# A fused transformer block on one core: the image embedding split into three products, and a new order of the first projections

## The chip, the cores and the metric

One NeuronCore of a Trainium2 chip runs the whole kernel. The metric is the time of one execution on the device in microseconds, as the median of several runs; lower is better. Inputs lie in HBM and the result goes back there.

## The reference, cut to what matters

Eight items, each with 64 image tokens and 128 text tokens of width 256. The image tokens come from patches of 768 values through one matrix; then follow a layer norm, three projections (value, key, query), each with a batch norm over all 1536 tokens and a sigmoid, an attention that is linear in the tokens, a residual, and a feed-forward part with ternary weights.

```python
patches = patches.reshape(b, -1, p * p * c)          # 8 x 64 x 768
h = jnp.einsum('bnf,fh->bnh', patches, W)            # 768 -> 256
h = jnp.concatenate([h, txt], axis=1)                # 64 image + 128 text tokens
x = _layernorm(h)
def _branch(x, W, gamma, beta):                      # for v, k and q
    hf = jnp.einsum('bnd,ed->bne', x, W).reshape(B * N, D)
    hn = (hf - mean(hf, 0)) * rsqrt(var(hf, 0) + BN_EPS) * gamma + beta
    return jax.nn.sigmoid(4.0 * (hn - V_TH))
vv = einsum('bhnd,bhne->bhde', v_h, v_h)
out = einsum('bhnd,bhde->bhne', heads(q * k) * scale, vv)
h = h + out @ Wp.T + bp
h = h + ffn(_layernorm(h))                           # ternary 256 -> 1024, gelu, norm, ternary 1024 -> 256
```

Everything is asked in 32-bit floats.

## The kernel before, in words

The kernel is written engine by engine: each of TensorE (PE), VectorE (DVE), ScalarE (ACT), GpSimd (POOL) and SyncE (SP) has its own list of instructions that it runs in the order written, and semaphores tie the lists together. The 1536 tokens are 12 tiles of 128, in three groups of four tiles: group 0 is the image, groups 1 and 2 are text. They are always taken in the order `first` = 1, `second` = 2, `image` = 0.

Products of full precision are made in two ways. A product of plain fp32 operands goes to TensorE as it stands. Otherwise an operand is split: ScalarE copies it to a `hi` part of type fp32r, VectorE subtracts that from the original to get a `lo` part, and three fp32r products (hi by hi, hi by lo, lo by hi) are summed in PSUM.

The head, which the change touches, runs like this. SP loads, in this order, image chunks 0, 1 and 2 (each `embed[:, f, :]`, 128 partitions by 512 token columns and 256 weight columns), text group `first`, chunk 3, text group `second`, chunk 4, the identity, chunk 5, the value weights, the key and query weights, and the rest. TensorE makes warm-up products, then `embed_chunk(f)` (L615) for f = 0 to 4 in fp32, four products of 128x256 a chunk into banks 0 to 3. Meanwhile VectorE takes the statistics of the two text groups (`norm_statistics`, L1008), GpSimd the inverse root (`norm_rsqrt`, L891); ScalarE normalises text group `first` into `xn` (L807, after GpSimd has made an offset for it), VectorE text group `second` (`normalise`, L1023).

A group of `xn` is then turned by TensorE (`xnT_group`, eight 128x128 transposes into two banks, one for each half k of the features), split by ScalarE (`xT_hi`, L748) and by VectorE (`xT_lo`, L1037), which reads the bank once more. Then it is multiplied with the weights (`qkv` and `qkv_lows_last`, six products of 128x512 for a half c of the outputs of one of V, K, Q and one group).

Eight PSUM banks are handed on by a fixed list (`bank_uses`, L55), which the change leaves as it is. Before the first product into a bank, `claim` (L426) makes TensorE wait until the previous holder was read; for a bank with transposes that is the `xT_lo` of that bank:

```python
            if kind == "xnT":
                k, group = at
                return xT_lo_ready, DIM_CHUNKS * order.index(group) + k + 1
```

The list gives bank 4 first to the transposes k = 0 of group `first` and then to the product V, c = 0, group `first`.

TensorE's order in the head before: chunks 0 to 4, transposes of `first`, chunk 5, V0 of `first` (V with c = 0), transposes of `second`, V1 of `first`, V0 of `second`, transposes of `image`, V1 of `second`, V0 and V1 of `image`, then K0 of the three groups, K1, and so on. VectorE's order: statistics of the text, `normalise` of `second`, `w_lo(V)`, `xT_lo` of `first`, statistics of the image out of the embedding's banks, `xT_lo` of `second`, `normalise` of `image` (which waits for ScalarE's copies of the embedding out of PSUM, L816), `w_lo(K)`, batch statistics of V0 `first`, `xT_lo` of `image`, batch statistics of V0 `second` and V1 `first`, then of V0 `image`, after which the batch norm of V0 can be made, then of V1, K0, K1, Q0 and Q1 in turn. ScalarE makes the sigmoids as each batch norm comes ready.

Of the kernel before, what the change touches and what calls it, by code (L numbers as in the profile page):

```python
# [22 lines left out]
P = 128  # L23
# [8 lines left out]
GROUP_TILES = 4  # L32
# [15 lines left out]
STATISTICS_AFTER = (((3,), (4,), (), (5,)), ((6, 7), (8,), (9,), (10,)), ((11,), (), (), ()))  # L48

# [112 lines left out]
def block(  # L162
# [6 lines left out]
    with ExitStack() as ctx:  # L169
        def sem(name):  # L170
            return ctx.enter_context(nc.semaphore(name))
# [5 lines left out]
        def place(name, shape, dt=fp32, at=None):  # L177
            size = int(np.prod(shape[1:])) * floats
            if at is None:
                at = -(-offset[0] // 32) * 32  # L180
                offset[0] = at + size
            return nc.alloc_sbuf_tensor_at(name, shape, dt, offset=at), at, at + size
# [11 lines left out]
        act_qkv, at_qkv, _ = place("act_qkv", [P, 3 * DIM_CHUNKS, TOKENS])  # L194

# [112 lines left out]
        text_minus_mean_ready, text_offset_ready = sem("text_minus_mean_ready"), sem("text_offset_ready")  # L308
        xn_ready, xn2_ready = [sem(f"xn_ready_n{n}") for n in range(GROUPS)], [sem(f"xn2_ready_p{pair}") for pair in range(PAIRS)]
# [115 lines left out]
        def _(pe):  # L425
# [17 lines left out]
            def transpose_xn(k, group):  # L443
                what = ("xnT", k, group)
                bank = claim(what)
                for i, t in enumerate(tiles_of(group)):
                    if k == 0:
                        pe.wait_ge(xn_ready[order.index(group)], i + 1)
                    last = pe.transpose(bank[:, P * i:P * (i + 1)], xn[:, t, P * k:P * (k + 1)], identity)
                last.then_inc(bank_full[BANK[what]], 1)  # L450
# [171 lines left out]

            def xnT_group(group):
                for k in range(DIM_CHUNKS):
                    transpose_xn(k, group)

            first, second, image = order
            for f in range(5):
                embed_chunk(f)
            pe.wait_ge(identity_loaded, 16)  # L630
            xnT_group(first)
            embed_chunk(5)
# [3 lines left out]
            qkv_lows_last(V, 0, second, 1)  # L636
            xnT_group(image)
            qkv(V, 1, second)
            qkv(V, 0, image, lows_ready=DIM_CHUNKS * 2)
            qkv(V, 1, image)  # L640
            pe.wait_ge(w_qkv_lo_ready, 2)
            qkv(K, 0, first)
# [95 lines left out]
        def _(act):  # L738
# [65 lines left out]
            act.wait_ge(text_loaded[0], 16)  # L804
            act.wait_ge(text_offset_ready, 1)
            for i, t in enumerate(tiles_of(first)):
                act.activation(xn[:, t, :], h[:, t, :], ACT.Identity, bias=text_offset[:, i:i + 1],  # L807
                               scale=norm_rstd[:, 0, t:t + 1]).then_inc(xn_ready[0], 1)
            act.wait_ge(w_v_loaded, 16)
            w_hi(V)  # L810
            for k in range(DIM_CHUNKS):
                xT_hi(k, first)
            for t in range(IMAGE_TILES):
                bank = full(("embed", t))
                act.wait_ge(norm_stat, 2 * GROUP_TILES + t + 1)
                act.activation(h[:, t, :], bank[:, 0:DIM], ACT.Copy).then_inc(embed_ready, 1)  # L816
            for k in range(DIM_CHUNKS):
                xT_hi(k, second)
# [67 lines left out]
        def _(pool):  # L886
# [74 lines left out]
            ts = slice(GROUP_TILES * first, GROUP_TILES * (first + 1))  # L961
            pool.wait_ge(norm_moment, GROUP_TILES)
            pool.tensor_scalar(text_minus_mean[:, :], norm_moments[:, 0, ts, 0], -1.0, None, ALU.mult)\
                .then_inc(text_minus_mean_ready, 1)
            norm_rsqrt(1, first)
            pool.wait_ge(text_minus_mean_ready, 1)
            pool.wait_ge(norm_rstd_ready, 1)
            pool.tensor_tensor(text_offset[:, :], text_minus_mean[:, :], norm_rstd[:, 0, ts], ALU.mult)\
                .then_inc(text_offset_ready, 1)
            norm_rsqrt(2, second)  # L970
# [4 lines left out]
            for n in range(GROUPS):  # L975
                pool.wait_ge(xn_ready[n], GROUP_TILES)
# [26 lines left out]
        def _(dve):  # L1003
# [151 lines left out]
            first, second, image = order  # L1155
            dve.wait_ge(text_loaded[0], 16)
# [3 lines left out]
            normalise(1, second)  # L1160
# [178 lines left out]
```

## Time and profile before

| | before |
|---|---|
| runs timed | 128.74, 128.76, 129.38 us; median 128.76 us |
| the profiled execution's own time | 129.3 us |
| its span (first to last instruction) | 127.5 us |
| PE busy | 122.8 us, 96% of the span |
| DVE busy | 100.1 us, 79% |
| ACT busy | 69.6 us, 55% |
| POOL busy | 59.6 us, 47% |
| HBM traffic | 6.80 MB read, 1.57 MB written |

The busy times are unions of an engine's instructions; the ends of PE's products are modelled, so that its share is an upper bound of what it does. The profile's own execution stands 0.5 us above the median of the runs, and its span 1.8 us below its own time.

### The profile page before, as it was taken

What the parts mean: (1) busy time and instruction counts of PE and PEld (TensorE: products, weight loads), DVE (VectorE), ACT (ScalarE), POOL (GpSimd) and SP (SyncE); (2) the same over time, 40 slices, a digit from 0 to 9 for tenths busy, and PEclk for the clock granted to TensorE, in tenths of its full rate; (3) what the DMA queues carried; (4) which work ended last, traced back from release to release, by engine and by line L of the source; (5) the groups of instructions that cost most, each with busy time, mean ns of one, the idle gap of its engine ahead of it and who ended that gap; (6) DMA issues with size and microseconds to landing.
All of it is one profiled execution on the core that took longest, in us unless ns stands there. A gap on an engine that the chain in (4) does not pass through costs nothing.

```text
span 127.5 us, 2535 instructions
## 1 busy us (share of the span) xinstructions
PE 122.8 (96%) x966; PEld 107.4 (84%) x966; DVE 100.1 (79%) x240; ACT 69.6 (55%) x106; POOL 59.6 (47%) x81
## 2 busy tenths in 40 slices
PE   6999999999999999899999999999999999999991
PEld 6888887888788897599977858898899899999990
DVE  0028698998989799968899699998899959995621
ACT  4001949996999460597036658797753556530000
POOL 1004303017580144159237999999899892200000
DMA  4899992011000300000000000000001110112212
GB/s 139 272 408 394 418 406 95 5 47 38 0 0 3 87 0 5 0 0 5 0 0 0 0 0 8 3 0 0 5 0 41 41 41 5 41 41 82 79 50 82
DMA packets 4620, 9.06 MB, mean 71 GB/s; under 512 B 640, under 2 KB 2688, under 8 KB 4352
## 3 DMA queue, kind: packets, MB, share of 16 engines
q1 hardware_dynamic: 4608, 8.90, 19.7%
q8 instruction: 8, 0.13, 0.4%
q14 instruction: 4, 0.03, 0.1%
HBM read 6.80 MB, written 1.57 MB: 66 GB/s over the span
## 4 chain that ended last, share of the span: by engine, by line
PE 49%; DVE 28%; POOL 7%; DMA 6%; issue 4%; ACT 2%; SPq 2%; DVEq 0%; POOLq 0%; ACTq 0%
PE psum L434 18%; PE psum L440 8%; PE psum L583 8%; PE psum L590 8%; DMA h<-text_in 6%; DVE bn_stats L1052 6%; POOL bn_rstd L921 3%; DVE norm_stats L1012 3%; DVE xnT_lo L1037 2%; DVE xn L1026 2%; DVE up_sign L1068 2%; DVE down_sign L1074 2%; PE psum L461 2%; POOL h L928 2%; PE psum L536 1%
## 5 line engine op out<-in xcount | busy, mean ns | idle before, releaser
L434 PE MATMUL psum<-down_sign,gT_hi 128*128 128x256 f32 x96 | 23.6, 286 | 0.0
L434 PE MATMUL psum<-down_sign,gT_lo 128*128 128x256 f32 x96 | 23.3, 283 | 0.0
L798 ACT ACTIVATE gT_hi<-psum,columns 128x512 fp32r<-128x512 f32 x24 | 15.1, 689 | 8.1 <-PE psum L440 8.1
L434 PEld LDWEIGHTS psum<-down_sign,gT_lo 128*128 128x128 f32 x96 | 18.4, 191 | 0.1
L434 PEld LDWEIGHTS psum<-down_sign,gT_hi 128*128 128x128 f32 x96 | 18.3, 191 | 0.1
L1132 DVE SCALAR_TENSOR_TENSOR gT_lo<-psum,columns,gT_hi 128x512 fp32r<-128x512 f32 x24 | 16.8, 743 | 1.6 <-ACT gT_hi L798 1.5
L793 ACT ACTIVATE g<-psum 128x1024 f32<-128x1024 f32 x12 | 12.3, 1026 | 5.6 <-PE psum L590 4.6
L1118 DVE BATCH_NORM_STATS2 g_stats<-g 128x6 f32<-128x512 f32 x24 | 15.2, 673 | 0.0
L766 ACT ACTIVATE act_qkv<-psum,bn_shift,bn_slope 128x512 f32<-128x512 f32 x18 | 12.7, 787 | 4.0 <-DVE bn_shift L1086 4.0
L1012 DVE BATCH_NORM_STATS2 norm_stats<-h 128x6 f32<-128x256 f32 x20 | 7.3, 414 | 9.3 <-DMA h<-text_in 9.2
L583 PE MATMUL psum<-up_sign,x2T_hi 128*128 128x512 f32 x48 | 13.9, 412 | 0.0
L494 PE MATMUL psum<-xnT_hi,w_qkv_hi 128*128 128x512 f32 x32 | 13.1, 409 | 0.0
L590 PE MATMUL psum<-up_sign,x2T_low 128*128 128x512 f32 x48 | 13.0, 392 | 0.0
L494 PE MATMUL psum<-xnT_lo,w_qkv_hi 128*128 128x512 f32 x32 | 12.5, 392 | 0.0
L494 PE MATMUL psum<-xnT_hi,w_qkv_lo 128*128 128x512 f32 x32 | 12.5, 390 | 0.0
L921 POOL TENSOR_TENSOR bn_rstd<-bn_var,minus_half 128x1 f32<-128x1 f32 x6 | 3.7, 614 | 18.5 <-DVE bn_var L1062 18.5
L440 PE MATMUL psum<-squares,g 128*128 128x128 f32 x96 | 12.3, 273 | 0.0
L618 PE MATMUL psum<-embed 128*128 128x256 f32 x48 | 12.1, 414 | 0.0
L1052 DVE BATCH_NORM_STATS2 bn_stats<-psum 128x6 f32<-128x512 f32 x18 | 11.8, 686 | 0.0
L618 PEld LDWEIGHTS psum<-embed 128*128 128x128 f32 x48 | 10.1, 214 | 1.5
L440 PEld LDWEIGHTS psum<-squares,g 128*128 128x128 f32 x96 | 10.9, 140 | 0.4
L590 PEld LDWEIGHTS psum<-up_sign,x2T_low 128*128 128x128 f32 x48 | 9.0, 188 | 2.0
(108 smaller groups left out, 249.9 us busy)
## 6 DMA issues: line engine op xcount, KB each, us to landing
embed<-embed_in SPq DMA_DIRECT2D x6, 384.0 KB, 6.6
out<-h SPq DMA_DIRECT2D x12, 128.0 KB, 1.7
h<-text_in SPq DMA_DIRECT2D x2, 512.0 KB, 7.4
w_up<-w_up_in SPq DMA_DIRECT2D x1, 1024.0 KB, 9.9
w_down<-w_down_in SPq DMA_DIRECT2D x1, 1024.0 KB, 11.9
w_qkv<-w_qkv_in SPq DMA_DIRECT2D x1, 512.0 KB, 8.6
w_qkv<-w_qkv_in SPq DMA_DIRECT2D x1, 256.0 KB, 8.0
w_proj<-w_proj_in SPq DMA_DIRECT2D x1, 256.0 KB, 12.0
```

What stands on the lines that cost most here:

```text
L434: last = pe.matmul(dst, stationary, moving, start=(i == 0), stop=(i == len(pairs) - 1))
L440: last = pe.transpose(bank[:, P * i:P * (i + 1)], source, identity)
L494: last = pe.matmul(bank, stationary, moving, start=(i == 0), stop=(i == len(pairs) - 1))
L583: pe.matmul(bank, x2T_hi[:, k, at], w, start=(k == 0), stop=False)
L590: last = pe.matmul(bank, x2T_low[:, k, at], w, start=False, stop=(k == DIM_CHUNKS - 1))
L618: last = pe.matmul(psum[:, BANK[("embed", t)], 0:DIM], embed[:, f, P * t:P * (t + 1)], embed[:, f, GROUP:GROUP + DIM], start=(f == 0), sto ...
L766: act.activation(act_qkv[:, j, cols(group)], psum[:, BANK[what], :], ACT.Sigmoid, bias=bn_shift[:, j:j + 1], scale=bn_slope[:, j:j + 1])\
L793: act.activation(g[:, GROUP_TILES * (s % 2) + i, :], psum[:, bank:bank + 2, :], ACT.Gelu)\
L798: act.activation(gT_hi[s % 2][:, c, :], full(("gT", c, order[s])), ACT.Copy, scale=ln_w[:, c:c + 1])\
L1052: dve.bn_stats(bn_stats[:, j, 6 * group:6 * (group + 1)], full(("qkv", m, c, group)))\
L1118: dve.bn_stats(g_stats[:, t, half, :], g[:, GROUP_TILES * (s % 2) + i, 512 * half:512 * (half + 1)])\
L1132: dve.scalar_tensor_tensor(gT_lo[s % 2][:, c, :], psum[:, BANK[what], :], ln_w[:, c:c + 1], gT_hi[s % 2][:, c, :].bitcast(fp32), ALU.mult, ...
```

## The change

Three parts, all in the head. (1) Chunks 1 and 2 of the image embedding no longer go to TensorE as fp32: ScalarE copies each to `embed_hi`, VectorE subtracts to `embed_lo` (both 128x768), and TensorE makes twelve fp32r products of 128x256 a chunk in place of four fp32 ones. (2) Text group `first` is normalised by VectorE; of group `second`, two tiles by ScalarE and two by GpSimd. ScalarE now copies the embedding out of PSUM after its `xT_hi` of `second`, and not ahead of it. (3) TensorE's order: chunk 5 comes ahead of the transposes of `first`; V1 of `second` comes ahead of the transposes of `image`; K0 of `first` comes ahead of V0 of `image`.

```diff
+SPLIT_CHUNKS = (1, 2)
...
+        embed_hi, _, after = place("embed_hi", [P, len(SPLIT_CHUNKS), GROUP + DIM], fp32r, at_qkv)
+        embed_lo, _, _ = place("embed_lo", [P, len(SPLIT_CHUNKS), GROUP + DIM], fp32r, after)
...
@@ tensor: transpose_xn
                     if k == 0:
-                        pe.wait_ge(xn_ready[order.index(group)], i + 1)
+                        if group == order[1] and i >= 2:
+                            pe.wait_ge(xn_pool_ready, i - 1)
+                        else:
+                            pe.wait_ge(xn_ready[order.index(group)], i + 1)
@@ tensor
+            def embed_split(j):
+
+                pe.wait_ge(embed_hi_ready, j + 1)
+                hi, lo = embed_hi[:, j, :], embed_lo[:, j, :]
+                for t in range(IMAGE_TILES):
+                    pe.matmul(psum[:, BANK[("embed", t)], 0:DIM], hi[:, P * t:P * (t + 1)], hi[:, GROUP:GROUP + DIM],
+                              start=False, stop=False)
+                pe.wait_ge(embed_lo_ready, j + 1)
+                for t in range(IMAGE_TILES):
+                    dst, at = psum[:, BANK[("embed", t)], 0:DIM], slice(P * t, P * (t + 1))
+                    pe.matmul(dst, hi[:, at], lo[:, GROUP:GROUP + DIM], start=False, stop=False)
+                    pe.matmul(dst, lo[:, at], hi[:, GROUP:GROUP + DIM], start=False, stop=False)
...
-            for f in range(5):
+            embed_chunk(0)
+            embed_split(0)
+            embed_split(1)
+            for f in range(3, PATCH_CHUNKS):
                 embed_chunk(f)
             pe.wait_ge(identity_loaded, 16)
             xnT_group(first)
-            embed_chunk(5)
             qkv_lows_last(V, 0, first, 0)
             xnT_group(second)
             qkv(V, 1, first)
             qkv_lows_last(V, 0, second, 1)
+            qkv(V, 1, second)
             xnT_group(image)
-            qkv(V, 1, second)
+            pe.wait_ge(w_qkv_lo_ready, 2)
+            qkv(K, 0, first)
             qkv(V, 0, image, lows_ready=DIM_CHUNKS * 2)
             qkv(V, 1, image)
-            pe.wait_ge(w_qkv_lo_ready, 2)
-            qkv(K, 0, first)
             qkv(K, 0, second)
@@ scalar
-            act.wait_ge(text_loaded[0], 16)
-            act.wait_ge(text_offset_ready, 1)
-            for i, t in enumerate(tiles_of(first)):
-                act.activation(xn[:, t, :], h[:, t, :], ACT.Identity, bias=text_offset[:, i:i + 1],
-                               scale=norm_rstd[:, 0, t:t + 1]).then_inc(xn_ready[0], 1)
+            for j, f in enumerate(SPLIT_CHUNKS):
+                act.wait_ge(embed_loaded[f], 16)
+                act.activation(embed_hi[:, j, :], embed[:, f, :], ACT.Copy).then_inc(embed_hi_ready, 1)
             act.wait_ge(w_v_loaded, 16)
             w_hi(V)
             for k in range(DIM_CHUNKS):
                 xT_hi(k, first)
+            act.wait_ge(text_loaded[1], 16)
+            act.wait_ge(text_offset_ready, 1)
+            for i, t in enumerate(tiles_of(second)[0:2]):
+                act.activation(xn[:, t, :], h[:, t, :], ACT.Identity, bias=text_offset[:, i:i + 1],
+                               scale=norm_rstd[:, 0, t:t + 1]).then_inc(xn_ready[1], 1)
+            for k in range(DIM_CHUNKS):
+                xT_hi(k, second)
             for t in range(IMAGE_TILES):
                 bank = full(("embed", t))
                 act.wait_ge(norm_stat, 2 * GROUP_TILES + t + 1)
                 act.activation(h[:, t, :], bank[:, 0:DIM], ACT.Copy).then_inc(embed_ready, 1)
-            for k in range(DIM_CHUNKS):
-                xT_hi(k, second)
             act.wait_ge(w_kq_loaded, 16)
@@ gpsimd
-            ts = slice(GROUP_TILES * first, GROUP_TILES * (first + 1))
-            pool.wait_ge(norm_moment, GROUP_TILES)
+            ts = slice(GROUP_TILES * second, GROUP_TILES * (second + 1))
+            norm_rsqrt(1, first)
+            pool.wait_ge(norm_moment, 2 * GROUP_TILES)
             pool.tensor_scalar(text_minus_mean[:, :], norm_moments[:, 0, ts, 0], -1.0, None, ALU.mult)\
                 .then_inc(text_minus_mean_ready, 1)
-            norm_rsqrt(1, first)
+            norm_rsqrt(2, second)
             pool.wait_ge(text_minus_mean_ready, 1)
-            pool.wait_ge(norm_rstd_ready, 1)
+            pool.wait_ge(norm_rstd_ready, 2)
             pool.tensor_tensor(text_offset[:, :], text_minus_mean[:, :], norm_rstd[:, 0, ts], ALU.mult)\
                 .then_inc(text_offset_ready, 1)
-            norm_rsqrt(2, second)
+            pool.wait_ge(text_loaded[1], 16)
+            for t in tiles_of(second)[2:4]:
+                pool.tensor_scalar(xn[:, t, :], h[:, t, :], norm_moments[:, 0, t, 0:1], norm_rstd[:, 0, t:t + 1],
+                                   ALU.subtract, ALU.mult).then_inc(xn_pool_ready, 1)
             norm_rsqrt(3, image)
@@ vector
+            for j, f in enumerate(SPLIT_CHUNKS):
+                dve.wait_ge(embed_hi_ready, j + 1)
+                dve.tensor_tensor(embed_lo[:, j, :], embed[:, f, :], embed_hi[:, j, :].bitcast(fp32), ALU.subtract)\
+                    .then_inc(embed_lo_ready, 1)
             dve.wait_ge(text_loaded[0], 16)
             norm_statistics(0, 0, tiles_of(first))
             dve.wait_ge(text_loaded[1], 16)
             norm_statistics(0, GROUP_TILES, tiles_of(second))
-            normalise(1, second)
+            normalise(0, first)
```

## Rows read from the trace of the kernel before

**Rows 1.** The page, part 1: busy time, share of the span, instructions.

```profile
PE 122.8 (96%) x966; PEld 107.4 (84%) x966; DVE 100.1 (79%) x240; ACT 69.6 (55%) x106; POOL 59.6 (47%) x81
```

**Rows 2.** The chain that ended last: start us, us, what.

```profile
20.83 1.37 DVE xn L1026 x4
...
34.16 0.56 POOL bn_rstd L921
34.74 0.16 DVE bn_slope L1081
...
53.23 0.22 DVE bn_shift L1086
...
113.29 11.52 PE psum L434 x96
```

**Rows 3.** DVE's timeline in the head.

```profile
8.84 1.40 DVE L1012 BATCH_NORM_STATS2 norm_stats<-h 128x6 f32<-128x256 f32 x4 [8.84 <-DMA h<-text_in]
...
12.82 0.17 DVE L1020 TENSOR_SCALAR norm_var<-norm_moments 128x4 f32<-128x4 f32 x1
...
19.63 1.29 DVE L1037 TENSOR_TENSOR xnT_lo<-psum,xnT_hi 128x512 fp32r<-128x512 f32 x2 [0.52 <-ACT xnT_hi L748]
...
23.33 1.27 DVE L1037 TENSOR_TENSOR xnT_lo<-psum,xnT_hi 128x512 fp32r<-128x512 f32 x2
```

**Rows 4.** PE's timeline in the head: start us, us, engine line op, shapes.

```profile
15.11 1.89 PE L618 MATMUL psum<-embed 128*128 128x256 f32 x8
16.76 0.73 PE L472 MATMUL psum<-xnT_hi,w_qkv_hi 128*128 128x512 f32 x2
...
18.25 1.04 PE L449 MATMUL psum<-squares,xn 128*128 128x128 f32 x8
...
21.90 1.13 PE L449 MATMUL psum<-squares,xn 128*128 128x128 f32 x8
22.78 0.47 PE L494 MATMUL psum<-xnT_hi,w_qkv_hi 128*128 128x512 f32 x1
...
24.25 0.40 PE L494 MATMUL psum<-xnT_hi,w_qkv_hi 128*128 128x512 f32 x1
```

**Rows 5.** The waits of PE's weight loads: who waited, for whom, us, times, longest.

```profile
PEld psum L472 <- DVE xnT_lo L1037: 0.2, 1, 0.2
```

**Rows 6.** PE's timeline in two narrow stretches of the embedding.

```profile
4.16 2.77 PE L618 MATMUL psum<-embed 128*128 128x256 f32 x6
...
6.72 7.66 PE L618 MATMUL psum<-embed 128*128 128x256 f32 x34
```

**Rows 7.** ACT's timeline in the head; idle time before, and who ended it, in brackets.

```profile
14.88 1.08 ACT L748 ACTIVATE xnT_hi<-psum 128x512 fp32r<-128x512 f32 x2
17.73 1.38 ACT L816 ACTIVATE h<-psum 128x256 f32<-128x256 f32 x4 [1.77 <-DVE norm_stats L1012]
...
20.48 1.92 ACT L822 ACTIVATE up_abs<-w_up 128x2048 f32<-128x2048 f32 x1
```

**Rows 8.** Loads of chunks 2 and 5: issue on SP, then KB and us to landing.

```profile
1.63 0.42 SPq L386 DMA_DIRECT2D embed<-embed_in  x1
...
embed<-embed_in SPq DMA_DIRECT2D x1, 384.0 KB, 5.9
...
5.33 0.71 SPq L386 DMA_DIRECT2D embed<-embed_in  x1
...
embed<-embed_in SPq DMA_DIRECT2D x1, 384.0 KB, 8.0
```

**Rows 9.** POOL and DVE timelines: inverse roots, tile normalisation, and a collision.

```profile
13.07 1.01 POOL L894 TENSOR_TENSOR norm_rstd<-norm_var,minus_half 128x4 f32<-128x4 f32 x1 [0.79 <-DVE norm_var L1020]
...
29.38 0.93 POOL L921 TENSOR_TENSOR bn_rstd<-bn_var,minus_half 128x1 f32<-128x1 f32 x1 [1.67 <-DVE bn_var L1062]
...
30.34 0.69 DVE L1081 TENSOR_TENSOR bn_slope<-bn_rstd,bn_gain 128x1 f32<-128x1 f32 x1 [0.45 <-POOL bn_rstd L921]
...
68.39 2.45 POOL L916 TENSOR_SCALAR xn<-h,norm_moments,norm_rstd 128x256 f32<-128x256 f32 x2
```

More of the change, by code:

```diff
@@ L308, in block @@
         text_minus_mean_ready, text_offset_ready = sem("text_minus_mean_ready"), sem("text_offset_ready")
+        embed_hi_ready, embed_lo_ready = sem("embed_hi_ready"), sem("embed_lo_ready")
+        xn_pool_ready = sem("xn_pool_ready")
         xn_ready, xn2_ready = [sem(f"xn_ready_n{n}") for n in range(GROUPS)], [sem(f"xn2_ready_p{pair}") for pair in range(PAIRS)]
@@ L975, in _ @@
             for n in range(GROUPS):
-                pool.wait_ge(xn_ready[n], GROUP_TILES)
+                pool.wait_ge(xn_ready[n], 2 if n == 1 else GROUP_TILES)
+            pool.wait_ge(xn_pool_ready, 2)
             add_bias(range(0, 4))
```

## The prediction

> **What bounds the kernel now.** The page first: PE is busy 96% of the span, DVE 79% [rows 1]. That invites the reading "TensorE is the bound, so fewer TensorE cycles are a gain", and the next view, the chain that ended last, corrects it. From 20.8 us, where the image is normalised (L1026), to 53.2 us, where the last batch norm is ready (L1086), the chain runs through DVE, with GpSimd's inverse roots in between (34.16 DVE waits for L921, 34.74 it goes on) and once some of its bias additions, which stand ahead of such a root; only behind that does it go over to PE, up to the last 96 products from 113.3 us [rows 2]. In that middle part DVE mostly finds TensorE's banks ready and takes them in its fixed order. So the question for a change in the head is not how soon TensorE has done its products, but when DVE reaches two points: `normalise` of the image (20.83) and `xT_lo` of the image (23.33) [rows 2, 3]. What comes later there comes out later at the end, one for one, as everything behind it on DVE is back to back or waits for a root that DVE itself has started.
>
> The timeline of PE then shows what the order of the head is for. Chunk 5 stands at 15.11, behind the transposes of `first`; V0 of `first` follows at 16.76, the transposes of `second` at 18.25, those of `image` at 21.90, V1 of `second` at 22.78 and V0 of `image` at 24.25 [rows 4]. The waits of the weight loads show what V0 of `first` was held by: 0.2 us for DVE's `xT_lo`, not for ScalarE's `hi` [rows 5]. That is the bank: V0 of `first` goes into bank 4, which the transposes k = 0 of the same group hold until `xT_lo` has read it. Chunk 5 is the work that hid this round trip.
>
> **The embedding.** The first six products of chunk 0 come 0.43 us apart, the later ones 0.216 apart [rows 6] (six steps from 4.16 to 6.72; 34 products span 7.66, the eight of chunk 5 1.89 [rows 4], and (7.66 - 1.89) / 26 is 0.222 with one slow step among them, 0.216 without). That is half the pace, as of the lower of TensorE's two levels (1.2 and 2.4 GHz), after nothing but warm-up products; both kernels have it alike. Chunks 1 to 4 end ahead of the transposes, 0.89 before 15.11, at 14.22 (the eight transposes of a group take 0.88, 21.90 to 22.78 [rows 4]); 32 products back from there chunk 1 starts at 7.3.
> A chunk in fp32 is 8 x 0.216 = 1.73. In three fp32r products it is 12 x 0.12 = 1.44: 11.52 us for 96 products of 128x256 with the same types [rows 2]. The two chunks save 0.6 together.
> Their copies are new. ScalarE's `hi` of 768 columns: 512 take about 0.6 (two in 1.08), 2048 take 1.92 [rows 7], so 0.8. DVE's `lo`: 512 take 0.7 (two in 1.29) [rows 3], so 0.95. Chunk 1's are done long before 7.3. Chunk 2 lands at 1.63 + 5.9 = 7.5 [rows 8], `hi` at 8.4, `lo` at 9.4. TensorE: split 0 from 7.3 to 8.75, hi by hi of split 1 to 9.2, a pause of 0.2 for `lo`, the other eight to 10.4; chunks 3 to 5 in 5.2, to 15.6. Chunk 5 lands at 13.3 [rows 8], before its turn at 13.9. Bounds: no copy later than TensorE gives 10.2, 0.2 earlier; at the prices of 2048 and twice 512 (1.92 and 1.4) `lo` is there at 10.8 and chunk 3 starts at 11.8, 1.4 later. The floor of all is chunk 5's landing, 13.3 + 1.73 = 15.05, 0.55 earlier than I take.
> The two `lo` also sit ahead of the text's statistics on DVE, which began at 8.84 as the text landed and had their second variance at 12.82 [rows 3]. They start at about 9.3 now. The second group's statistics still waited for their own text in between, and this gap swallows nearly all of the 0.5. Nothing is charged. On ScalarE, only `w_hi(V)` is queued behind the two copies, which waits for its weights longer; on DVE, `normalise` of `first` needs only the root of the first group and is done by 14.4, and TensorE wants it at 15.6. SP's loads stay as they are.
>
> **The round trip that loses its cover.** Transposes of `first` run from 15.6 to 16.5, so TensorE is 0.25 ahead of 16.76, with the same work behind it. But V0 of `first` can start only when bank 4 was read: half the transposes with their tail 0.65, `hi` 0.6, `lo` 0.7, hand-overs 0.05, so 2.0 behind 15.6, at 17.6 to 17.65. TensorE pauses for 1.1 us, and V0 of `first` is 0.9 late instead of 0.25 early. The transposes of `second` follow at 19.15 in place of 18.25.
>
> **The second text group.** GpSimd has the second root at about 14.1 as before (13.07 + 1.01 [rows 9]), makes the offset, and needs 2.45 for its two tiles (68.39, the same operation and shape [rows 9]): 17.1. ScalarE makes its two in the pause behind `hi` of `first`, by 18.4. Both are hidden, as the transposes come at 19.15; the cover is 2.0 and 0.75, and what goes beyond it would be paid in full. Behind GpSimd's tiles stands the image's root, which is not asked for before 20.
>
> **The image.** ScalarE makes `hi` of `second` from 19.8 to 20.8 and only then the four copies (1.38 [rows 7]), to 22.2; `normalise` of the image starts there, 1.35 later than 20.83. It is done at 23.5, and still not what ends last: V1 of `second` now stands ahead of the transposes. Those come 0.9 late by the pause and 1.4 more by this product (22.78 to 24.25, less its slow first step [rows 4]), at 24.2. Bank full at 24.85 (ScalarE is out of the copies, the K weights and `up_abs`, 1.92 [rows 7], by 24.7), `hi` at 25.45, so `xT_lo` of the image at 25.45 in place of 23.33: 2.1 later. DVE would be there at 22.2 + 2.5 = 24.7 and idles for 0.75.
> K0 of `first` fills TensorE meanwhile; V0 of `image` starts at 24.2 + 0.88 + 1.4 = 26.45 in place of 24.25, 2.2 later and in step with DVE. K0 being early gains nothing: DVE takes K0 behind V1.
>
> **The sum.** 0.9 (pause) + 1.4 (V1 of `second`) - 0.2 (slack ahead of `xT_lo` before, and rounding) = 2.1 us. The profiled execution took 129.3 with a span of 127.5; that makes 131.4 and 129.6. The median of the runs, 128.76, lies 0.5 under that execution, so I predict 130.9.
>
> **The port of DVE and GpSimd.** The trace has a collision: at 29.38 a root takes 0.93 where another takes 0.56, and at 30.34 a DVE operation on one column takes 0.69 where another takes 0.16, each with the other engine at work in SBUF [rows 2, 9]. In the new head GpSimd's tiles (14.6 to 17.1) lie beside `w_lo(V)` (from 14.8), an operation with two SBUF inputs. By the rows it grows by 0.5, from 0.7 to 1.2, and is done ahead of `xT_lo` at 16.9: nothing.
> The Trainium skill ("SBUF — State Buffer", Terms) says that the port pair these two engines share is locked for a whole instruction and the loser blocks. By that, `w_lo(V)` could be held to the end of both tiles; the rows agree in kind, not in such a length.
>
> **The rivals.**
> (a) The forecast, slower by 2.1. Its own range goes from +1.55 (the floor by chunk 5's landing) to +3.5 (the dearest copies, 1.4 more), 130.3 to 132.3. Chance 0.62.
> (b) The port is held for both tiles: `w_lo(V)` from 17.1 to 17.8, so `xT_lo` of `first` starts 0.85 later: +2.95, 131.7. For it, the collision [rows 2, 9]; against it, that these cost 0.4 and 0.5, not 2. Chance 0.08.
> (c) The shift pulls that collision apart, which lies on the chain: 0.37 + 0.53 come back, +1.2, 130.0. Against it, both sides start from the same DVE events and move together. Chance 0.12.
> (d) TensorE is the bound after all (96% [rows 1]): then the 0.6 saved in the two chunks comes out, 128.2, faster. It decides if `xT_lo` of the image starts before 23.33; against it stand bank 4 [rows 5] and V1 of `second`, either of which is larger. Chance 0.06.
> (e) The delay is real but waits further on swallow it, 128.8. Against it, up to 53.2 the chain has only DVE and what DVE itself sets off on GpSimd [rows 2]. Chance 0.07.
> (f) In the new pause TensorE falls to its lower level: the 18 products from V0 of `first` to V0 of `second` would go at half the pace; at 0.23 each now (six in 1.4) that is 4.1 us more on top of the 2.1, 135. The trace has no pause of 1.1 us in mid-run to judge by. Chance 0.05.
>
> **The numbers.** Slower by over 0.5%, which is about what runs of this kernel can tell from no change: (a), (b), (c) and (f), 0.87. Within 0.5%: (e), 0.07. Faster: (d), 0.06. The range leaves out (d), (e) and (f), 0.18, and takes in (a), (b) and (c): 129.7 to 132.3.
>
> **What would show it.** Right: a pause of PE of about 1.1 us ahead of V0 of `first`, ended by `xT_lo`; transposes of `image` near 24.2; `xT_lo` of the image near 25.4 with DVE idle ahead of it, ended by ScalarE; the last `bn_shift` of the chain near 55.3. Wrong: the embedding's last product later than 16 or earlier than 15; `xT_lo` of the image within 1 us of 23.3; or a `bn_shift` at the end of the chain that is less late than that `xT_lo`.

## The result, and the profile after

The changed kernel takes 131.15 us (median of 5 runs, 130.98 to 131.7), the kernel before 128.85 us (5 runs, 128.74 to 129.38). The ratio is 1.0173, with a 95% interval of 1.0148 to 1.0199: slower by 2.3 us. The profiled execution has a time of its own of 131.55 us and a span of 129.8 us, 2.25 and 2.3 us above those of before. Forecast were 130.9, 131.4 and 129.6.

The page (the line answers to [rows 1]) shows TensorE and ScalarE as busy as before. VectorE has 2.1 us more, its two `lo` copies of 0.96, and GpSimd 2.6, its two tiles:

```profile
PE 123.0 (95%) x974; PEld 107.3 (83%) x974; DVE 102.2 (79%) x242; ACT 70.2 (54%) x106; POOL 62.2 (48%) x83
```

TensorE has no more work than before while the kernel is 2.3 us longer, so the loss lies in what it waits for and in the order of its work. The chain that ended last says where (start, duration, what; it answers to [rows 2]):

```profile
1.63 6.04 DMA embed<-embed_in
7.69 0.85 ACT embed_hi L831
8.57 0.97 DVE embed_lo L1191
...
10.80 5.19 PE psum L628 x24
15.99 0.45 PE psum L459 x4
16.46 0.60 ACT xnT_hi L773
17.09 0.70 DVE xnT_lo L1070
...
17.84 0.72 PE psum L482 x2
...
24.48 0.45 PE psum L459 x4
24.95 0.61 ACT xnT_hi L773
...
25.58 1.29 DVE xnT_lo L1070 x2
...
55.47 0.22 DVE bn_shift L1119
...
115.55 11.52 PE psum L441 x96
```

In the kernel before, the same chain has no TensorE work at all ahead of `xT_lo` of the image. It starts with the landing of text group `second` (at 11.07) and goes on through VectorE, GpSimd's root and ScalarE:

```profile
3.04 8.03 DMA h<-text_in
...
14.12 1.38 DVE xn L1026 x4
15.50 0.60 DVE w_qkv_lo L1032
16.10 1.20 DVE xnT_lo L1037 x2
...
19.11 0.50 ACT xnT_hi L748
```

So the change has put TensorE on the path, and two steps stand in it that the chain of before did not have. The first is TensorE's wait for the round trip at 16.46 and 17.09: its transposes, ScalarE's `hi`, VectorE's `lo`, and only then V0 of `first`. The second is TensorE itself ahead of the image's transposes: from 17.84 to 24.48 it works without a stop, with one product (V1 of `second`) more than before in that stretch. From `xT_lo` of the image on, everything is late by the same amount: `xT_lo` 25.58 against 23.33, the last `bn_shift` 55.47 against 53.23, the last 96 products 115.55 against 113.29, which is 2.25, 2.24 and 2.26.

TensorE's timeline in the head (start, duration, engine, line, operation, count; in brackets the idle time before and who ended it) answers to [rows 4]:

```profile
4.16 3.38 PE L628 MATMUL psum<-embed 128*128 128x256 f32 x8
7.19 0.82 PE L638 MATMUL psum<-embed_hi 128*128 128x256 f32 x4
...
8.80 0.64 PE L638 MATMUL psum<-embed_hi 128*128 128x256 f32 x4
9.58 0.39 PE L643 MATMUL psum<-embed_lo,embed_hi 128*128 128x256 f32 x1
...
10.64 5.35 PE L628 MATMUL psum<-embed 128*128 128x256 f32 x24
15.83 1.04 PE L459 MATMUL psum<-squares,xn 128*128 128x128 f32 x8
17.84 0.72 PE L482 MATMUL psum<-xnT_hi,w_qkv_hi 128*128 128x512 f32 x2 [0.97 <-DVE xnT_lo L1070]
...
19.33 1.04 PE L459 MATMUL psum<-squares,xn 128*128 128x128 f32 x8
...
24.32 1.03 PE L459 MATMUL psum<-squares,xn 128*128 128x128 f32 x8
```

The pause ahead of V0 of `first` stands there in brackets, 0.97 us and ended by VectorE's `xT_lo`, where before chunk 5 filled it. The waits of the weight loads (engine, tile, line, whom they waited for: us, times, longest) show the same, where [rows 5] had 0.2:

```profile
PEld psum L482 <- DVE xnT_lo L1070: 1.2, 1, 1.2
PEld psum L504 <- ACT act_qkv L791: 1.2, 1, 1.2
```

The second of them was not foreseen: K0 of the image goes into the bank that V0 of `first` held, and waits for that sigmoid. By then VectorE is far behind TensorE, so nobody waits for K0.

ScalarE's timeline answers to [rows 7]: behind the two new copies to `embed_hi` stand its two tiles of `second` (L839), and the copies of the embedding (L846) now come behind `hi` of `second`, with `up_abs` (L850) behind them.

```profile
17.43 1.09 ACT L839 ACTIVATE xn<-h,text_offset,norm_rstd 128x256 f32<-128x256 f32 x2
...
20.94 1.22 ACT L846 ACTIVATE h<-psum 128x256 f32<-128x256 f32 x4
22.51 1.96 ACT L850 ACTIVATE up_abs<-w_up 128x2048 f32<-128x2048 f32 x1
24.95 1.09 ACT L773 ACTIVATE xnT_hi<-psum 128x512 fp32r<-128x512 f32 x2 [0.40 <-PE psum L459]
```

VectorE's timeline answers to [rows 3]; the last two lines lie at the batch norm of V1 (V with c = 1):

```profile
14.92 0.93 DVE L1065 TENSOR_TENSOR w_qkv_lo<-w_qkv,w_qkv_hi 128x512 fp32r<-128x512 f32 x1 [0.52 <-ACT w_qkv_hi L770]
...
22.19 1.38 DVE L1059 TENSOR_SCALAR xn<-h,norm_moments,norm_rstd 128x256 f32<-128x256 f32 x4 [0.31 <-ACT h L846]
...
25.58 1.29 DVE L1070 TENSOR_TENSOR xnT_lo<-psum,xnT_hi 128x512 fp32r<-128x512 f32 x2 [0.80 <-ACT xnT_hi L773]
...
32.60 0.69 DVE L1114 TENSOR_TENSOR bn_slope<-bn_rstd,bn_gain 128x1 f32<-128x1 f32 x1 [0.45 <-POOL bn_rstd L949]
...
33.40 0.59 DVE L1119 SCALAR_TENSOR_TENSOR bn_shift<-bn_moments,bn_minus_slope,bn_offset 128x1 f32<-128x1 f32 x1
```

VectorE idles for 0.80 us ahead of `xT_lo` of the image and is set off by ScalarE: it is no longer VectorE that is late there, as it was before, but what feeds it. GpSimd's timeline (it answers to [rows 9]) has the two tiles done at 17.18 and the collision at the batch norm of V1 as it was:

```profile
14.76 2.42 POOL L1001 TENSOR_SCALAR xn<-h,norm_moments,norm_rstd 128x256 f32<-128x256 f32 x2
...
31.64 0.93 POOL L949 TENSOR_TENSOR bn_rstd<-bn_var,minus_half 128x1 f32<-128x1 f32 x1 [1.66 <-DVE bn_var L1095]
```

### The profile page after: what moved, and what is told of

Its sections match the earlier page's. It is cut to its first block, busy times and chain, and to the rows that moved or that the text cites. A ratio compares the mean times of both kernels' runs of the same rounds, so it can differ in the third digit from the quotient of the medians.

```text
span 129.8 us, 2555 instructions
## 1 busy us (share of the span) xinstructions
PE 123.0 (95%) x974; PEld 107.3 (83%) x974; DVE 102.2 (79%) x242; ACT 70.2 (54%) x106; POOL 62.2 (48%) x83
## 4 chain that ended last, share of the span: by engine, by line
PE 59%; DVE 22%; POOL 6%; DMA 5%; issue 3%; ACT 2%; SPq 1%; POOLq 0%; DVEq 0%
PE psum L441 18%; PE psum L447 8%; PE psum L593 8%; PE psum L600 8%; DVE bn_stats L1085 6%; DMA embed<-embed_in 5%; PE psum L628 4%; POOL bn_rstd L949 3%; PE psum L504 2%; DVE up_sign L1101 2%; DVE down_sign L1107 2%; PE psum L471 2%; POOL h L956 2%; DVE xnT_lo L1070 2%; PE psum L459 1%
## 5 line engine op out<-in xcount | busy, mean ns | idle before, releaser
L441 PEld LDWEIGHTS psum<-down_sign,gT_lo 128*128 128x128 f32 x96 | 18.4, 191 | 0.1
L1173 DVE SCALAR_TENSOR_TENSOR h<-psum,g_rstd,h 128x256 f32<-128x256 f32 x12 | 5.7, 473 | 6.2 <-PE psum L441 6.2
L944 POOL TENSOR_SCALAR xn<-h,norm_moments,norm_rstd 128x256 f32<-128x256 f32 x8 | 9.7, 1223 | 0.4
L922 POOL TENSOR_TENSOR norm_rstd<-norm_var,minus_half 128x4 f32<-128x4 f32 x3 | 3.3, 1090 | 13.6 <-DVE norm_var L1053 13.6
```

The lines of the kernel that those rows point to most:

```text
L441: last = pe.matmul(dst, stationary, moving, start=(i == 0), stop=(i == len(pairs) - 1))
L944: pool.tensor_scalar(xn[:, t, :], h[:, t, :], norm_moments[:, 1, t, 0:1], norm_rstd[:, 1, t:t + 1], ALU.subtract, ALU.mult).then_inc(xn2_r ...
```

## The experiments

Twelve kernels were run, each timed against the kernel before on the same chip. Differences to the changed kernel are taken between medians. The kernel before itself had medians between 128.85 and 129.07 beside them, and by the ratios the same differences come out up to 0.25 us otherwise (experiment 7: 0.3 in place of 0.5). The start of the head scatters from one execution to the next (last section), so beside the medians two stretches inside each profile are used, behind that start: from the transposes of `first` to `xT_lo` of the image (column A), and from there to the last `bn_shift` (column B).

| kernel | median, us | ratio to before, 95% | A | B |
|---|---|---|---|---|
| before | 128.85 | | 9.11 | 29.90 |
| changed | 131.15 | 1.0173 (1.0148 to 1.0199) | 9.75 | 29.89 |
| changed, no split chunks | 131.16 | 1.0164 (1.0140 to 1.0187) | 9.75 | 29.95 |
| changed, chunk 5 back | 129.86 | 1.0057 (1.0035 to 1.0078) | 10.29 | 29.94 |
| changed, V1 and K0 back | 130.63 | 1.0121 (1.0099 to 1.0144) | 9.25 | 29.91 |
| the same and copies back | 129.94 | 1.0070 (1.0045 to 1.0095) | 8.59 | 29.91 |
| the same and another bank | 130.07 | 1.0097 (1.0062 to 1.0132) | 8.60 | 29.90 |
| changed, another bank | 130.76 | 1.0150 (1.0122 to 1.0178) | 9.31 | 29.93 |
| changed, bias later | 130.62 | 1.0151 (1.0125 to 1.0178) | 9.79 | 29.57 |
| parts 1 and 2 alone | 128.52 | 0.9976 (0.9959 to 0.9992) | 9.07 | 29.91 |
| parts 1 and 2, bias later | 128.22 | 0.9948 (0.9928 to 0.9967) | 8.97 | 29.54 |
| part 2 alone | 128.72 | 0.9987 (0.9964 to 1.0010) | 8.96 | 29.88 |
| part 1 alone | 129.30 | 1.0031 (1.0007 to 1.0055) | 9.68 | 29.91 |
| before, bias later | 128.39 | 0.9968 (0.9944 to 0.9992) | 9.40 | 29.54 |

In the orders with chunk 5 behind the transposes of `first`, A holds chunk 5 (1.7 to 1.9 us) too; it is compared only among kernels with the same place of chunk 5, and by more than some 0.3 us there, since the same order gave 9.11 before and 9.40 with the bias later. With chunk 5 ahead of the transposes it is steadier: 9.75, 9.75 and 9.79 in the three kernels that differ only elsewhere. Column B is the main finding: it is 29.9 us in every kernel whose bias additions stand where they did, wherever `xT_lo` of the image came to lie between 22.2 and 25.6 us. It also settles the place of K0 of `first`, which no run moved by itself: K0 stands behind the transposes of the image in either order, and B is 29.89 with K0 ahead of V0 of `image` and 29.91 with it behind V1 (experiment 3).

In the headings below, "the orders as before" take in ScalarE's copies of the embedding ahead of `hi` of `second`, which the list of the change has under part 2.

**1. The split chunks taken out.** Theory: the pause and V1 make the loss, and the split gives almost nothing.

```diff
-            embed_chunk(0)
-            embed_split(0)
-            embed_split(1)
-            for f in range(3, PATCH_CHUNKS):
+            for f in range(PATCH_CHUNKS):
                 embed_chunk(f)
```

(the `hi` and `lo` copies go as well)

> The changed kernel with its first part undone: chunks 1 and 2 go to TensorE in fp32 again, no hi and lo copies of them. Theory (the split saves almost nothing, as the changed kernel's own timeline has chunk 3 at 10.64 us, held by the lo of chunk 2, where 16 fp32 products of 0.216 from 7.31 end at 10.77): transposes of the first group 0.1 us later, the whole 0.1 us slower than the changed kernel, about 131.25. Rival (the split is worth the 0.6 us that TensorE's product count says): 0.6 us slower, about 131.75.

Measured 131.16, where the changed kernel took 131.15. TensorE's timeline:

```profile
4.16 11.90 PE L628 MATMUL psum<-embed 128*128 128x256 f32 x48
15.89 1.04 PE L459 MATMUL psum<-squares,xn 128*128 128x128 f32 x8
```

The transposes behind these 48 fp32 instructions (two to a product) start at 15.89, 0.06 us behind those of the changed kernel. The part has no effect on the changed kernel that these runs can tell; the rival that gave it 0.6 us falls. What the split does to the embedding differs by execution: in the ten profiles that have it, from the first split product to chunk 3 takes 3.06 to 4.77 us, where sixteen fp32 instructions take 3.46. In eight of the ten, chunk 3 starts 1.1 us behind the end of chunk 2's `lo`, so chunk 2's landing and its two copies set it; at best, with that landing at 6.56 or 6.65, 0.4 us is saved.

**2. Chunk 5 back behind the transposes of `first`.** Theory: the pause goes.

```diff
-            for f in range(3, PATCH_CHUNKS):
+            for f in range(3, PATCH_CHUNKS - 1):
                 embed_chunk(f)
             pe.wait_ge(identity_loaded, 16)
             xnT_group(first)
+            embed_chunk(5)
             qkv_lows_last(V, 0, first, 0)
```

> The changed kernel with chunk 5 behind the transposes of the first group again, all else as changed. Theory (the round trip of bank 4, transposes to hi to lo to V0, lost its cover): V0 of the first group starts near 16.6 us in place of 17.84, everything behind it keeps that lead, 1.2 us faster than the changed kernel, about 129.95, still slower than before by the rest. Rival (TensorE's pause is idle time that costs nothing, the order behind it sets the time): no change, 131.15.

Measured 129.86, 1.3 us less. TensorE's timeline shows chunk 5 in the gap and V0 of `first` without a wait. (This profile's embedding also ran ahead, chunk 3 at 10.08 and not 10.64, so its times lie about 0.6 early; what is gone is the pause.)

```profile
13.53 1.07 PE L459 MATMUL psum<-squares,xn 128*128 128x128 f32 x8
14.44 1.89 PE L628 MATMUL psum<-embed 128*128 128x256 f32 x8
15.98 0.80 PE L482 MATMUL psum<-xnT_hi,w_qkv_hi 128*128 128x512 f32 x2
```

**3. V1 of `second` and K0 of `first` back.** Two readings of the sum: each term by itself (V1's 1.4 comes back), or a path that the next one takes over at once.

```diff
-            qkv(V, 1, second)
             xnT_group(image)
-            pe.wait_ge(w_qkv_lo_ready, 2)
-            qkv(K, 0, first)
+            qkv(V, 1, second)
             qkv(V, 0, image, lows_ready=DIM_CHUNKS * 2)
             qkv(V, 1, image)
+            pe.wait_ge(w_qkv_lo_ready, 2)
+            qkv(K, 0, first)
```

> The changed kernel with V1 of the second group back behind the transposes of the image, and K0 of the first group back behind V1 of the image. Theory as a path (what is late next counts): the transposes of the image now wait for DVE's normalised tiles to 23.6 us, and ScalarE is in up_abs until 24.55, so xT_lo of the image starts at 25.2 in place of 25.58: 0.4 us faster, about 130.75. Rival, the sum of the forecast taken at its word (V1 ahead of the transposes costs 1.4 by itself): 1.4 us faster, about 129.75.

Measured 130.63, 0.5 us less, not 1.4. ScalarE's timeline and then VectorE's say why:

```profile
22.06 1.95 ACT L850 ACTIVATE up_abs<-w_up 128x2048 f32<-128x2048 f32 x1
23.95 1.12 ACT L773 ACTIVATE xnT_hi<-psum 128x512 fp32r<-128x512 f32 x2
```

```profile
21.74 1.38 DVE L1059 TENSOR_SCALAR xn<-h,norm_moments,norm_rstd 128x256 f32<-128x256 f32 x4 [0.31 <-ACT h L846]
...
24.62 1.29 DVE L1070 TENSOR_TENSOR xnT_lo<-psum,xnT_hi 128x512 fp32r<-128x512 f32 x2 [0.29 <-ACT xnT_hi L773]
```

The copies of the embedding come late on ScalarE, `normalise` of the image starts only at 21.74, and `up_abs` behind the copies holds ScalarE to 23.95. The transposes could have come 1.4 us earlier, their inputs and their reader could not.

**4. The same, and ScalarE's copies ahead of `hi` of `second` again.**

```diff
-            for k in range(DIM_CHUNKS):
-                xT_hi(k, second)
             for t in range(IMAGE_TILES):
                 bank = full(("embed", t))
                 act.wait_ge(norm_stat, 2 * GROUP_TILES + t + 1)
                 act.activation(h[:, t, :], bank[:, 0:DIM], ACT.Copy).then_inc(embed_ready, 1)
+            for k in range(DIM_CHUNKS):
+                xT_hi(k, second)
```

> As the kernel with V1 back behind the transposes of the image, and ScalarE copies the embedding out of PSUM ahead of its hi of the second group again. Theory as a path: normalisation of the image starts near 21.9 us, up_abs ends at 23.6, xT_lo of the image starts at 24.4 in place of 25.58: 1.15 us faster than the changed kernel, about 130.0; what is left against before is the pause at bank 4. Rival (ScalarE's order is off the path): as the kernel with V1 back alone, whatever that gives.

Measured 129.94, 1.2 us less than the changed kernel. V1's product is worth its price only together with the place of the copies. With experiment 2, both orders come to 1.3 + 1.2 = 2.5 us.

**5. Another bank for V0 of `first`.** This tests that the pause is the bank and not the data: V0 of `first` goes into bank 6, and bank 4 passes from the transposes of `first` to those of `second`.

```diff
-            use(("xnT", k, group), 4 + 2 * n + k)
+            use(("xnT", k, group), 4 if k == 0 else 5 + 2 * n)
...
-    use(("qkv", V, 0, first), 4)
+    use(("qkv", V, 0, first), 6)
...
-    use(("qkv", V, 0, second), 6)
+    use(("qkv", V, 0, second), 4)
```

> The changed kernel in its changed order, but V0 of the first group goes into bank 6, which nothing holds yet, the k = 0 transposes of the second group into bank 4 behind the first group's, and V0 of the second group into bank 4 behind those. Theory (the pause ahead of V0 is the bank, which is free only when xT_lo has read it): V0 starts on ScalarE's hi near 17.1 us in place of 17.84, but its last two products still want xT_lo, so it ends 0.57 earlier and the whole is 0.55 us faster than the changed kernel, about 130.6. Rival (the pause is the hi copy or the operands, not the bank): no change, 131.15.

Measured 130.76, 0.4 us less; the two intervals overlap, but column A is shorter by 0.44. V0 of `first` starts 1.38 us behind the transposes instead of 2.01, and its wait is now for `hi`, which it needs as an operand, as the waits of the weight loads show:

```profile
PEld psum L482 <- ACT xnT_hi L773: 0.2, 1, 0.2
```

So the bank made up about 0.6 us of the pause. V0 of `first` then takes 1.66 us in place of 1.49, which leaves the 0.44. The rest of the pause is the way through ScalarE, whose `hi` V0 needs; other work, such as chunk 5, can cover it.

**6. Parts 1 and 2 alone, all orders as before.**

```diff
-            for f in range(5):
+            embed_chunk(0)
+            embed_split(0)
+            embed_split(1)
+            for f in range(3, PATCH_CHUNKS - 1):
                 embed_chunk(f)
             pe.wait_ge(identity_loaded, 16)
             xnT_group(first)
             embed_chunk(5)
```

(against the kernel before; part 2 comes with it, but not the late copies)

> The changed kernel with all of TensorE's order and ScalarE's order of the copies as before (chunk 5 behind the transposes of the first group, V1 of the second group and K0 of the first group behind, copies ahead of hi); the split chunks and the shared normalisation stay. Theory (all of the loss is the order, and as paths the two gains of 1.3 and 1.2 add here, because chunk 5 covers the round trip and the copies are through before): 2.5 us faster than the changed kernel, about 128.6, which is 0.3 to 0.5 under the kernel before. Rival (the two parts that stay cost something too, such as DVE's lo copies ahead of the text's statistics): slower than before, about 129.5.

Measured 128.52, 2.6 us less than the changed kernel and 0.24% under before. The whole loss is the new order. Of the 2.6, 1.4 lie between this kernel and that of experiment 4 (129.94), which differ in chunk 5's place alone.

**7. The bias additions later.** The collision at the batch norm of V1, which rival (c) saw pulled apart, did not move. Here VectorE's side of it is taken away:

```diff
+            pool.wait_ge(bn_ready, 2)
             add_bias(range(0, 4))
```

> The changed kernel with one more wait on GpSimd: its first four bias additions start only when the batch norm of V1 is ready, so that they no longer run beside the small DVE operations that make it. Theory (the collision of 0.53 and 0.37 us at bn_slope and bn_shift of V1 lies on the chain; what is late next is GpSimd, whose four additions of 2.8 us now end at 35.9, so that the root of K0 comes at 35.95 in place of 36.41): 0.45 us faster than the changed kernel, about 130.7. Rival (the collision is off the chain or moves to the next DVE operations): no change, 131.15.

Measured 130.62; the interval overlaps that of the changed kernel, but column B shrinks by 0.32, and VectorE's rows at that batch norm are short again, 0.16 for 0.69 and 0.22 for 0.59:

```profile
32.00 0.16 DVE L1115 TENSOR_TENSOR bn_slope<-bn_rstd,bn_gain 128x1 f32<-128x1 f32 x1 [0.45 <-POOL bn_rstd L949]
...
32.27 0.22 DVE L1120 SCALAR_TENSOR_TENSOR bn_shift<-bn_moments,bn_minus_slope,bn_offset 128x1 f32<-128x1 f32 x1
```

The two rows are 0.90 shorter and 0.32 reaches the end, since GpSimd is next, as expected: the root of K0 stands behind the delayed additions and starts 10.48 us behind `xT_lo` of the image, 10.83 in the changed kernel. The root of V1 itself keeps its 0.93 (0.94 here). It runs beside a weight split of VectorE and not beside the additions.

**8. Part 2 alone**, every chunk in fp32 and the orders as before: text group `first` by VectorE, `second` by ScalarE and GpSimd.

```diff
-            normalise(1, second)
+            normalise(0, first)
```

(with ScalarE's and GpSimd's tiles as in the change)

> The kernel before with the second part of the change alone: the first text group normalised by DVE, the second by ScalarE and GpSimd; chunks all in fp32, TensorE's and ScalarE's order as before. Theory (DVE is through with the first group earlier, by about 13.5 us, but TensorE's transposes still come behind chunk 4 at 14.2; what remains is 0.1 us on DVE up to the image): 0.1 under the kernel before, about 128.85, and 0.3 above the kernel with parts 1 and 2. Rival (all of that kernel's 0.4 comes from this part): about 128.5.

Measured 128.72 against 128.96, which the interval (0.9964 to 1.0010) does not tell from nothing. The profiles do show a gain on the chain of before: `xT_lo` of `first` starts 4.55 us behind the second text group's statistics (10.25 to 14.80), in the kernel before 4.92 (11.10 to 16.02). The chain of this kernel starts with the landing of the value weights instead, and `normalise` of a text group no longer stands in it. Whether all of experiment 6's 0.24% is this stays open.

**9. Parts 1 and 2 with the bias later**: the edits of 6 and 7 together.

> The kernel with parts 1 and 2 of the change in the order of before, with the later bias additions as well. Theory (both gains lie on the one chain and add): 0.45 us under the kernel with parts 1 and 2 alone, about 128.15, 0.7 under the kernel before. Rival (the collision moves elsewhere): as that kernel, about 128.6.

Measured 128.22, ratio 0.9948 (0.9928 to 0.9967). This is the lowest median of all, 0.5% under before; its interval overlaps those of experiments 6 and 11.

**10. Part 1 alone.** The copies of chunks 1 and 2 come, the normalisation and the orders stay as before.

```diff
-            for f in range(5):
+            embed_chunk(0)
+            embed_split(0)
+            embed_split(1)
+            for f in range(3, 5):
                 embed_chunk(f)
```

> The kernel before with the first part of the change alone: chunks 1 and 2 in three fp32r products with their hi and lo copies. Theory (DVE's lo of chunk 2 pushes the first group's statistics back by 0.6 us, and here ScalarE's normalisation of that group hangs on them; its last tile comes at 15.0 us, the transposes wait for it though chunk 4 is done at 14.1, and V0 of the first group starts 0.4 later): 0.3 us slower than before, about 129.25. Rival (TensorE's 0.6 us saved come through): 0.4 to 0.6 faster, about 128.4.

Measured 129.30, slower by 0.3% (0.07 to 0.55). TensorE's timeline shows the text group late, with the transposes broken in two, and V0 of `first` 3.13 us behind their start where before had 2.54 (14.22 to 16.76):

```profile
14.00 0.82 PE L456 MATMUL psum<-squares,xn 128*128 128x128 f32 x3
14.99 0.77 PE L456 MATMUL psum<-squares,xn 128*128 128x128 f32 x5 [0.17 <-ACT xn L833]
...
17.13 0.81 PE L479 MATMUL psum<-xnT_hi,w_qkv_hi 128*128 128x512 f32 x2
```

The `lo` copies sit ahead of the text's statistics on VectorE, which start at 9.33 (before: 8.84), and without part 2 ScalarE's four tiles of `first`, from 12.86 (12.38), are then late for TensorE. With part 2 as well this cost does not show (experiment 6).

**11. The kernel before with the bias later**, the edit of 7.

> The kernel before with nothing but the later bias additions on GpSimd. Theory (the collision lies on the chain of the kernel before as well): 0.45 us faster, about 128.5. Rival: no change, 128.95.

Measured 128.39 against 128.96, ratio 0.9968 (0.9944 to 0.9992): the collision costs time in the kernel before too, and one wait takes 0.36 us of it away (column B).

**12. Experiments 4 and 5 together.** Theory: the bank gives its 0.4 once more.

> The changed kernel with V1 of the second group, K0 of the first group and ScalarE's copies as before, and V0 of the first group in bank 6. Chunk 5 stays ahead of the transposes. Theory (the pause and the order behind it lie one after the other on the path, so their gains add): 1.15 and 0.5 us, 1.65 faster than the changed kernel, about 129.45. Rival (with the order mended the pause is no longer on the path): as that kernel without the bank, about 129.9.

Measured 130.07; the theory falls. Column A is 8.60 against 8.59 without the other bank. ScalarE's timeline with the bank:

```profile
19.10 1.38 ACT L844 ACTIVATE h<-psum 128x256 f32<-128x256 f32 x4 [0.29 <-DVE norm_stats L1045]
20.38 1.08 ACT L773 ACTIVATE xnT_hi<-psum 128x512 fp32r<-128x512 f32 x2
```

With the copies ahead of `hi` of `second`, that `hi` waits for the copies, the copies wait for VectorE's statistics of the image, and these stand behind `xT_lo` of `first`. The path from the transposes of `first` then goes through VectorE and ScalarE alone, and how soon TensorE starts V0 of `first` no longer matters. The bank is worth 0.4 only while TensorE's order sets the time. So the expectation of experiment 4, that what it leaves is the pause at bank 4, falls too. What it leaves is chunk 5's place, but by another way: its 1.7 us stand ahead of that path, while A is only 0.48 shorter without it (8.59, against 9.07 in experiment 6).

## Why the prediction was right, and where it was off

- **What bounds the kernel.** Right from the image on. Column B is constant to 0.07 us over eleven kernels, and what `xT_lo` of the image loses appears at the last products: 2.25 there, 2.26 at the end.
- **The embedding.** The step "The two chunks save 0.6 together" was mis-sized. Chunk 3 started at 10.64, not 10.4. The first split began at 7.19, and the two chunks' sixteen fp32 instructions of 0.216 (two to a product) from there would have let chunk 3 start at 10.65: nothing was saved, as experiment 1 says of the time. Chunk 2's landing (7.67), `hi` (0.85) and `lo` (0.97) end at 9.54 and set when the second split can go on; TensorE pauses for them (its fifth product starts 0.78 us behind its first, in the first split 0.66), and the first split itself took 1.61, not 1.44. The single prices were good: 0.8 forecast against 0.84 and 0.85, 0.95 against 0.97. Chunk 1's copies, "done long before 7.3", ended only at 6.99.
- **The round trip.** Right: V0 of `first` at 17.84 (forecast 17.6 to 17.65), its start 2.01 us behind the transposes (2.0), the pause 0.97 to 1.2 by the two views (1.1). Experiment 2 gives 1.3 us back without it. The bank is about 0.6 of it (experiment 5), the way through ScalarE the rest.
- **The second text group.** Right: GpSimd's tiles end at 17.18 (17.1), ScalarE's at 18.52 (18.4), both ahead of 19.33.
- **The image.** Right in its times: `normalise` 22.19 (22.2), transposes 24.32 (24.2), `xT_lo` 25.58 (25.45), VectorE idle for 0.80 (0.75).
- **The sum.** 2.1 forecast, 2.3 measured; what is missing is the 0.2 by which the embedding ended late. That the two profiled executions can be laid side by side so closely is luck: TensorE's slow first steps end at 7.10 us in the one and at 7.15 in the other, while other executions of this case have it at 4.8 to 7.1 (last section). And "0.9 (pause) + 1.4 (V1 of `second`)" holds along one path and is not a list of independent prices: V1 alone gives back 0.5 (experiment 3), since the late copies and `up_abs` are next, only 0.5 us behind.
- **The port.** The forecast let `w_lo(V)` grow from 0.7 to 1.2; it grew to 0.93, hidden as forecast. It began 0.16 us after GpSimd's first tile of about 1.21 us and ended at 15.85, before that tile's end at 15.98. The Trainium skill ("SBUF — State Buffer", Terms) says that the one that loses the shared port pair blocks fully for the other's whole instruction; the trace shows a slower operation here and not a block of that length, and the measurement decides. Other kernels of this case came out the other way round (last section).
- **The rivals.** (b) fell by that 0.93. (c) fell: 0.93 and 0.69 at the batch norm of V1 stayed as they were; both sides start from the same event. (d) and (e) fell by the result. (f) fell: the products behind the pause came 0.23 us apart, and the granted clock was 1.00 from 18 to 22 us.

Two things had no place in the forecast: K0's wait for a bank (0.78 us of TensorE, which nobody waits for) and the scatter of the head's start from one execution to the next.

## What to carry to other kernels

Before work is moved, ask what it hides where it stands: chunk 5 looked like a product in the way and was the cover of a round trip through two other engines. A reordering on one engine is priced along the whole path, with the next limit beside each term, since undoing one of two steps may give back a third of its price. Replacing slow products by faster ones gains nothing where the landing of their operands and the copies that they need, one behind the other, end after TensorE's turn.

## What the runs showed of the hardware that was not expected

The start of the head scatters, in TensorE's pace and in the loads. Over the 14 profiles chunk 2 landed between 6.5 and 7.96 us, and of the first eight fp32 instructions one to seven came 0.43 us apart instead of 0.216. The same order of TensorE's work thus has its transposes of `first` at 13.24 us in one kernel (part 2 alone) and at 14.22 us before. The spread of before's own runs, 128.3 to 129.6 us over the chips, has this size. The prediction took the pace of 0.43 as that of TensorE's lower level; the windows of the changed kernel (stretch, length, busy time and count of PE, PEld, DVE, ACT, POOL, granted clock, DMA share, GB/s) seem to speak against it:

```profile
4.00:7.00 3.00, 3.00 (x9) 2.46 (x9) 0.96 (x1) 0.84 (x1) 0.00 (x0) 1.00 0.76 262
...
18.00:22.00 4.00, 4.00 (x22) 3.40 (x23) 3.45 (x12) 2.56 (x9) 1.03 (x1) 1.00 0.49 188
```

VectorE and GpSimd slow each other, and which of them paid went with the start (the profile's spans of GpSimd are rough). In eleven kernels `w_lo(V)` meets GpSimd's first tile of `second`. In six of them, the changed kernel among them, it began 0.134 to 0.164 us behind the tile: the tile kept its 1.22 us and `w_lo(V)` went from 0.69 to between 0.92 and 0.95. In the other five it began 0.101 to 0.131 us behind: it kept its 0.69, and the tile took 1.74 to 1.76, ending 0.94 us behind `w_lo(V)`. In the changed kernel neither costs time, but in the one with parts 1 and 2 alone this `w_lo(V)` of 0.95 us stands on the chain.

At the batch norm of V1 the small operations of VectorE end with GpSimd's bias additions: in the changed kernel 33.29 and 33.98, the additions 33.27 and 33.97. A VectorE operation on a single column so went from 0.16 to 0.69. GpSimd's root of 128x4 took 1.24 us beside VectorE's `normalise` where it had taken 1.01 before. On a chain of small operations this was 0.36 us of the kernel before (29.90 less 29.54 in column B).
